# Adapter layers rewritten with host-side layouts, three-pass products and streamed weights, page copies issued by Pool

## Chip, cores and metric

The kernel runs on one core of a Trainium2 chip. The metric is the device time of one execution in microseconds; of several executions the median counts.

## The reference

Four residual layers follow each other on x, eight sequences of 128 tokens with 512 features, all in float32:

```python
x = x + L0(x)   # x W^T + 2 * sum over the top 2 of 8 experts: gate * (x A_e^T) B_e^T
x = x + L1(x)   # gated feed-forward, 512 -> 1376 -> 512, with a rank-16 adapter per sequence on gate, up and down
x = x + L2(x)   # x W^T + b + 2 * (x A) B, one of 32 adapters per sequence
x = x + L3(x)   # attention: 32 query and 8 key heads of 128, rope, RMS norm, 512 cached keys per sequence
```

Layer 0's router adds 5.0 to the logit of the sequence's own expert, takes the top two and weighs them by a softmax. The adapters of layers 1 and 2 are chosen by an index per sequence. Layer 3 reads its cached keys and values through a table of 16 pages of 32 tokens per sequence (64 pages in all, of 256 KB with all heads, keys and values), masks the cache beyond the sequence's length, and has positions that start at that length.

## The kernel before

`build` (L67) calls four stages, each a block of five engine programs that start and end together at a barrier: `layer0` (L98), `layers12` (L451), `attention_setup` (L660) and `attention` (L769). Activations of the first three stages are kept transposed: features on the 128 partitions, four chunks of 128 features, 1024 tokens in two halves of 512.

**layer0** brings x, the weights of all adapter layers and their adapters into SBUF and turns each of them on PE (`transpose_groups`, L301, products with the identity), since the host hands them over in the reference's layouts. ACT and DVE copy the turned groups out of PSUM by turns (`copy_out`, L357). SP loads a ring of eight raw blocks (L256). Pool gathers the sequences' adapter rows: for each sequence an index is loaded from DRAM into a register (L277, L291), and six or two copies are issued (L282 to L287, L292, L293). The router's logits are full-precision products (L338); DVE finds the top two and the gates in a chain of dependent small operations (L397 to L422). `linear` (L321) does the products of layer 0 in full precision.

**layers12** keeps all weights turned in SBUF. Gate, up and down products run as three passes in float32r: a value is split into a high part (a cast on ACT) and a low part (value minus high, on DVE), and PE adds high x high, high x low and low x high (`product`, L507). The weights of gate and up are split block by block in two slots, `w_split`. The ranks (L516), their closing products (L538, L555), the ranks of the down adapter (L544) and the whole of layer 2 (L566, L567) are full-precision products. `own_rows` (L608) masks ranks to the own sequence. Beside this SP copies the pages that the block table names from DRAM to DRAM into `kv_scratch`, 128 copies of 256 KB: each loads its page number from the SBUF tile `pages` into a register (L498) and is issued from SP (L499). SP has no other work in this stage, and ends it with a wait for all copies (L501).

**attention_setup** turns x back for the residual (`acc`, L706, L714), splits x (L712 on ACT, L731 on Pool), makes the rope tables and masks (DVE L750 to L766, ACT L717, Pool L722 to L738), and SP stores both to DRAM, x as `x_scratch` (L695), tables and masks as `row_scratch` (L699), and waits for all stores.

**attention** runs 64 units, 8 key heads by 8 sequences, as a software pipeline over `SLOTS`: SP loads x, row tables, keys and values of a unit from the scratch tensors, and PE does scores, projections and values in three passes. `wait_weights` and the split of the first head's weights (L1138, L1291) stand at its start.

Of the kernel before, what the change touches and what calls it, by code (L numbers as in the profile page):

```python
# [15 lines left out]
P = 128  # L16
# [5 lines left out]
F = 1376  # L22
FC = (F + P - 1) // P
FR = F - (FC - 1) * P
FG = F // R
# [14 lines left out]
K_ID, K_BM, K_IO, K_E, K_FR, K_P, K_END = 0, 128, 136, 648, 656, 720, 721  # L40
# [4 lines left out]
KPAGE = PSIZE * DH  # L45


def constants():


    k = np.zeros((P, K_END), np.float32)
    k[:, K_ID:K_BM] = np.eye(P)
    k[:, K_BM:K_IO] = np.arange(P)[:, None] // R == np.arange(NB)[None]
# [3 lines left out]
    k[:, K_P] = np.arange(P)  # L57
    return k
# [8 lines left out]
def build(nc, a, out):  # L67

    with ExitStack() as ctx:
# [4 lines left out]
        ints = sb("ints", [P, 2, NB], i32)  # L74
        acc = sb("acc", [P, NB, D])


        rope_w = sb("rope_w", [P, 2, 2, DH])
# [4 lines left out]
        with ExitStack() as early:  # L83
            def early_sb(name, shape):
                return early.enter_context(nc.sbuf_tensor(name, shape, fp32))
            xT = early_sb("xT", [P, C, NT])
            with ExitStack() as middle:

                shapes = {"w2T": [C, D], "wgT": [C, F], "wuT": [C, F], "wdT": [FC, D], "agT": [C, P], "auT": [C, P], "adT": [FC, P],
                          "a2T": [C, P], "bgT": [F], "buT": [F], "bdT": [D], "b2R": [D], "bias2": [C]}  # L90
                weights = [middle.enter_context(nc.sbuf_tensor(name, [P] + shape, fp32)) for name, shape in shapes.items()]
                layer0(nc, a, const, xT, acc, ints, rope_w, banks, weights)
                layers12(nc, a, const, xT, acc, banks, weights, kv_scratch)
            attention_setup(nc, const, xT, ints, rope_w, banks, acc, x_scratch, row_scratch)
        attention(nc, a, out, const, banks, acc, x_scratch, row_scratch, kv_scratch)


def layer0(nc, a, const, xT_b, acc, ints, rope_w, banks, weights):  # L98

    w2T, wgT, wuT, wdT, agT, auT, adT, a2T, bgT, buT, bdT, b2R, bias2 = weights  # L100
    ident = const[:, K_ID:K_BM]

    def bank(n):
        return banks[:, n, :]

    with ExitStack() as ctx:
        def sb(name, shape, dt=fp32):
            return ctx.enter_context(nc.sbuf_tensor(name, shape, dt))

        def sem(name):  # L110
            return ctx.enter_context(nc.semaphore(name))

        xT_a = acc[:, :, :].rearrange("p b d -> p (b d)").rearrange("p (c t) -> p c t", c=C)
        RAW = 8
        raw = sb("raw", [P, RAW, C, P])
        w0T = sb("w0T", [P, C, D])
        wrT = sb("wrT", [P, C, E])
        a0T = sb("a0T", [P, C, P])
        b0T = sb("b0T", [P, D])
        rank_act = sb("rank_act", [P, 2, HALF * 2])  # L120

        area = sb("area", [P, 2 * D + F + 2 * NB * 256 + D + 64])
        o = 0
        ag_raw = area[:, o:o + D]; o += D
        au_raw = area[:, o:o + D]; o += D
        ad_raw = area[:, o:o + F]; o += F
        bg_raw = area[:, o:o + NB * 256].rearrange("p (b s r) -> p b s r", b=NB, s=R); o += NB * 256
        bu_raw = area[:, o:o + NB * 256].rearrange("p (b s r) -> p b s r", b=NB, s=R); o += NB * 256
        bd_raw = area[:, o:o + D].rearrange("p (b s r) -> p b s r", b=NB, s=4)

        logit = sb("logit", [P, NB, E])
        top = sb("top", [P, NB, E])
        topi = sb("topi", [P, NB, E], u32)
        rt = sb("rt", [P, 6, NB, E])
        gate16 = rank_act[:, 1, :].rearrange("p (t e r) -> p t e r", t=NB, e=E)

        flat_wdT = wdT[:, :, :].rearrange("p f d -> p (f d)")
        b0_sorted = flat_wdT[:, 0:D].rearrange("p (s b r) -> p s b r", b=NB, r=R)  # L140
        bd_sorted = flat_wdT[:, D:2 * D].rearrange("p (s b r) -> p s b r", b=NB, r=R)
        bg_sorted = flat_wdT[:, 2 * D:2 * D + NB * 256].rearrange("p (s b r) -> p s b r", b=NB, r=R)
        bu_sorted = flat_wdT[:, 2 * D + NB * 256:2 * D + 2 * NB * 256].rearrange("p (s b r) -> p s b r", b=NB, r=R)
        sorted_rows = {"b0": b0_sorted, "bd": bd_sorted, "bg": bg_sorted, "bu": bu_sorted}


        b0_in_order, b_in_order = sem("b0_in_order"), sem("b_in_order")
        consts_in, small_in = sem("consts_in"), sem("small_in")
        raw_in = [sem(f"raw_in{s}") for s in range(RAW)]
        gath_in, adapters2_in = sem("gath_in"), sem("adapters2_in")  # L150
        tr_filled = [sem("tr_filled0"), sem("tr_filled1")]
        tr_evac = [sem("tr_evac0"), sem("tr_evac1")]
        dve_step = sem("dve_step")
        router_in, router_exp, gates_ready = sem("router_in"), sem("router_exp"), sem("gates_ready")
        router_d = sem("router_d")
        gateT_filled, gateT_evac = sem("gateT_filled"), sem("gateT_evac")
        rank_filled, rank_evac = sem("rank_filled"), sem("rank_evac")
        lin_filled, lin_evac = sem("lin_filled"), sem("lin_evac")


        def rows(src, n, m=P):
            return src[n * P:n * P + m, :]

        def blockwise(dst, n, m=P):
            return dst[:, :, n * P:n * P + m]

        groups = []
        for t in range(NB):
            groups.append(("x", t))
        for n in range(C):  # L170
            groups.append(("w0", n))
        groups += [("a0", 0), ("wr", 0)]
        END0 = len(groups)
        for n in range(FC):
            groups += [("wg", n), ("wu", n)]
        groups += [("w2", n) for n in range(C)]
        groups.append(("b0", 0))
        GATHERS = len(groups)
        groups += [("ag", 0), ("au", 0)] + [("bg", n) for n in range(4)] + [("bu", n) for n in range(4)]
        groups += [("ad", n) for n in range(3)] + [("bd", 0)]  # L180
        for n in range(FC):
            groups.append(("wd", n))
        END1 = len(groups)

        ring = {}
        for g, (kind, n) in enumerate(groups):
            if kind not in ("ag", "au", "bg", "bu", "ad", "bd"):
                ring[g] = len(ring)
        ring_groups = {v: k for k, v in ring.items()}

        def fr(n):
            return P if n < FC - 1 else FR

        def load_of(g):

            kind, n = groups[g]
            s = raw[:, ring[g] % RAW, :, :]
            flat = s.rearrange("p c t -> p (c t)")
            if kind == "x":
                return flat, a["x"][n, :, :]  # L200
            if kind == "w0":
                return flat, rows(a["L0_cond_W"], n)
            if kind == "w2":
                return flat, rows(a["L2_cond_W"], n)
            if kind == "a0":
                return flat, a["L0_cond_A"].rearrange("e r d -> (e r) d")
            if kind == "b0":
                return s.rearrange("p c t -> p (c t)").rearrange("p (e k) -> p e k", e=E), \
                    a["L0_cond_B"].rearrange("e (g s) r -> g e (s r)", s=4)
            if kind == "wr":  # L210
                return flat[0:E, :], a["L0_cond_Wr"]
            if kind in ("wg", "wu"):
                return flat[0:fr(n), :], rows(a["L1_cond_W_gate" if kind == "wg" else "L1_cond_W_up"], n, fr(n))
            if kind == "wd":
                return s[:, :, 0:fr(n)], a["L1_cond_W_down"].rearrange("(c p) f -> p c f", p=P)[:, :, n * P:n * P + fr(n)]

        def transposes_of(g):

            kind, n = groups[g]
            b = banks[:, g % 2, :]  # L220
            if g in ring:
                s = raw[:, ring[g] % RAW, :, :]
            if kind in ("x", "w0", "w2", "a0", "wr", "wg", "wu", "ag", "au"):
# [3 lines left out]
                if src is None:  # L227
                    src = s.rearrange("p c t -> p (c t)")
# [38 lines left out]
        def _(pool):  # L267
# [8 lines left out]
            for b in range(NB):  # L276
# [3 lines left out]
                def row(name):  # L280
                    return a[name][0][bass.ds(k, 1)].rearrange("o r d -> (o r) d")
# [1068 lines left out]
```

## Time and profile before

| | us |
|---|---|
| median of three runs | 1592.86 (1590.73 to 1593.39) |
| the profiled execution | 1592.39 |
| its span, first to last instruction | 1590.7 |
| PE busy | 1495.1 (94%) |
| PE weight loads | 1212.5 (76%) |
| DVE / ACT / Pool busy | 891.9 / 899.9 / 814.0 |

The profile is of one execution. Matmuls are pipelined, so the sum of their durations is more than the time that they take; the distance of their starts is what one costs in a stream. PE's clock is told as the granted share of 2.4 GHz; its two levels are 1.2 and 2.4 GHz.

### The profile page before, as it was taken

What the parts mean: (1) busy time and instruction counts of PE and PEld (TensorE: products, weight loads), DVE (VectorE), ACT (ScalarE), POOL (GpSimd) and SP (SyncE); (2) the same over time, 40 slices, a digit from 0 to 9 for tenths busy, and PEclk for the clock granted to TensorE, in tenths of its full rate; (3) what the DMA queues carried; (4) which work ended last, traced back from release to release, by engine and by line L of the source; (5) the groups of instructions that cost most, each with busy time, mean ns of one, the idle gap of its engine ahead of it and who ended that gap; (6) DMA issues with size and microseconds to landing.
All of it is one profiled execution on the core that took longest, in us unless ns stands there. A gap on an engine that the chain in (4) does not pass through costs nothing.

```text
span 1590.7 us, 24392 instructions
## 1 busy us (share of the span) xinstructions
PE 1495.1 (94%) x7931; PEld 1212.5 (76%) x7931; DVE 891.9 (56%) x1883; ACT 899.9 (57%) x2298; POOL 814.0 (51%) x1006
## 2 busy tenths in 40 slices
PE   7799999999925999999999999999999999999996
PEld 5545766766314888888888888888888888888884
DVE  2423233223163667666676676766766667667664
ACT  1312222222024677777777777777777777777673
POOL 5400000000064666767767766676676676776661
PEclk7899999999966999999999999999999999999999
DMA  7804555500056334434434344344443443443321
GB/s 202 211 20 133 178 174 177 178 7 0 0 216 198 109 111 137 117 97 131 124 109 120 122 124 117 112 124 116 127 122 103 125 130 104 124 124 111 97 70 54
DMA packets 193850, 189.06 MB, mean 119 GB/s; under 512 B 142345, under 2 KB 147466, under 8 KB 191682
## 3 DMA queue, kind: packets, MB, share of 16 engines
q1 hardware_dynamic: 191266, 183.99, 38.5%
q0 software_dynamic: 2464, 3.57, 1.0%
q8 instruction: 63, 1.03, 0.3%
q14 instruction: 57, 0.47, 0.1%
HBM read 176.51 MB, written 44.56 MB: 139 GB/s over the span
## 4 chain that ended last, share of the span: by engine, by line
PE 66%; DVE 1%; DMA 1%; ACT 0%; POOL 0%; issue 0%; SPq 0%; POOLq 0%; DVEq 0%
PE banks L925 19%; PE banks L927 18%; PE banks L926 18%; PE banks L987 9%; PE banks L1009 2%; DMA w_raw<-in_L_cond_weights 1%; PE banks L1010 0%; DVE probs L1246 0%; DVE pT L1268 0%; DVE probs L1261 0%; ACT pT L1078 0%; DVE w L1238 0%; ACT w L1097 0%; POOL roped L1182 0%; DVE oT L1289 0%
## 5 line engine op out<-in xcount | busy, mean ns | idle before, releaser
L1268 DVE TENSOR_TENSOR pT<-banks,pT 128x512 fp32r<-128x512 f32 x320 | 221.3, 692 | 228.6 <-ACT pT L1078 228.6
L1078 ACT CAST pT<-banks 128x512 fp32r<-128x512 f32 x320 | 187.8, 587 | 186.8 <-PE banks L987 178.8
L1246 DVE CUSTOM_DVE_ANT_0 probs<-banks,row,factor 128x640 f32<-128x640 f32 x256 | 221.2, 883 | 95.8 <-PE banks L927 92.3
L1042 ACT ACTIVATE probs<-probs,stat 128x640 f32<-128x640 f32 x256 | 211.9, 829 | 90.1 <-DVE stat L1246 90.1
L925 PE MATMUL banks<-w,xb 128*128 128x512 f32 (+1 forms) x512 | 196.6, 384 | 40.0 <-DVE w L1238 38.0
L987 PE MATMUL banks<-const,probs 128*128 128x128 f32 x1280 | 192.4, 273 | 3.1 <-DVE probs L1261 3.1
L987 PEld LDWEIGHTS banks<-const,probs 128*128 128x128 f32 x1280 | 154.4, 140 | 51.4 <-DVE probs L1261 16.8
L722 POOL TENSOR_SCALAR rope_w<-rope_w 128x64 f32<-128x64 f32 x1 | 0.4, 431 | 365.0 <-POOLq L467 365.0
L927 PE MATMUL banks<-w,xb 128*128 128x512 f32 (+1 forms) x512 | 174.9, 342 | 0.0
L926 PE MATMUL banks<-w,xb 128*128 128x512 f32 (+1 forms) x512 | 174.6, 341 | 0.0
L925 PE MATMUL banks<-kT,qT 128*128 128x320 f32 x512 | 160.6, 314 | 5.0 <-DVE qT L1283 4.7
L927 PE MATMUL banks<-kT,qT 128*128 128x320 f32 x512 | 158.9, 310 | 0.0
L926 PE MATMUL banks<-kT,qT 128*128 128x320 f32 x512 | 158.4, 309 | 0.0
L1182 POOL TENSOR_TENSOR roped<-q_new,row 128x512 f32<-128x512 f32 x64 | 84.8, 1325 | 119.5 <-ACT q_new L1105 115.3
L1261 DVE TENSOR_SCALAR probs<-probs,sums 128x640 f32<-128x640 f32 x256 | 136.4, 554 | 2.3
L1195 POOL TENSOR_TENSOR roped<-kv_new,row 128x128 f32<-128x128 f32 x64 | 39.5, 617 | 190.7 <-ACT kv_new L1053 190.7
L925 PE MATMUL banks<-pT,v 128*128 128x512 f32 x320 | 132.0, 413 | 3.5 <-DVE pT L1268 3.5
L925 PEld LDWEIGHTS banks<-w,xb 128*128 128x128 f32 x512 | 98.1, 192 | 42.2 <-issue 37.9
L927 PE MATMUL banks<-pT,v 128*128 128x512 f32 x320 | 126.8, 396 | 0.0
L926 PE MATMUL banks<-pT,v 128*128 128x512 f32 x320 | 125.5, 392 | 0.0
L925 PEld LDWEIGHTS banks<-kT,qT 128*128 128x128 f32 x512 | 96.6, 189 | 17.8 <-issue 17.4
L927 PEld LDWEIGHTS banks<-w,xb 128*128 128x128 f32 x512 | 97.7, 191 | 11.5
(204 smaller groups left out, 3595.5 us busy)
## 6 DMA issues: line engine op xcount, KB each, us to landing
row<-row_scratch SPq DMA_DIRECT2D x64, 576.0 KB, 3.7
kv_scratch<-in_L_cond_kv_pages SPq DMA_DIRECT2D x128, 256.0 KB, 2.9
xb<-x_scratch SPq DMA_DIRECT2D x64, 512.0 KB, 4.6
w_raw<-in_L_cond_weights SPq DMA_DIRECT2D x80, 256.0 KB, 3.0
k_raw<-kv_scratch SPq DMA_DIRECT2D x64, 256.0 KB, 3.3
v_raw<-kv_scratch SPq DMA_DIRECT2D x64, 256.0 KB, 2.7
row_scratch<-rows SPq DMA_DIRECT2D x8, 576.0 KB, 3.0
x_scratch<-xs SPq DMA_DIRECT2D x8, 512.0 KB, 2.6
```

Source lines behind the costliest of these rows:

```text
L925: pe.matmul(dst, w[0], x[0], start=start, stop=False)
L926: pe.matmul(dst, w[0], x[1], start=False, stop=False)
L927: return pe.matmul(dst, w[1], x[0], start=False, stop=stop)
L987: last = pe.transpose(PT[g % 2][:, h * T:(h + 1) * T], probs[:, h, c * P:(c + 1) * P], ident)
L1009: pe.transpose(QT[:, h * T:(h + 1) * T], roped[:, h, :], ident)
L1042: nc.scalar.activation(probs[:, h, :], probs[:, h, :], ACT.Exp, bias=stat[:, h:h + 1], scale=-1.0, accum_out=sums[:, 0, h:h + 1]).then_inc ...
L1078: nc.scalar.copy(pT[g % 2][:, 0, :], PT[g % 2]).then_inc(pt_hi, 1)
L1182: nc.gpsimd.tensor_tensor(roped[:, 0:REP, :], q_new[:, :, :], whole(0), ALU.mult)
L1195: nc.gpsimd.tensor_tensor(roped[:, REP, :], k, tab[:, DH:2 * DH], ALU.mult)
L1246: nc.vector.tensor_tensor_reduce(out=probs[:, h, :].rearrange("p (n k) -> p n k", n=2), in0=score_pair(h), in1=row[u % 2][:, 4 * DH:ROW].r ...
L1261: nc.vector.tensor_scalar(probs[:, h, :], probs[:, h, :], sums[:, 1, h:h + 1], None, ALU.mult).then_inc(scaled, 1)
L1268: nc.vector.tensor_tensor(pT[g % 2][:, 1, :], PT[g % 2], pT[g % 2][:, 0, :].bitcast(fp32), ALU.subtract).then_inc(pt_lo, 1)
```

## The change

The host now hands over x, weights and adapters in the layouts that the products read, padded to 11 whole blocks of 128 for the feed-forward, so all transposes of the adapter layers are gone. Weights of layers 0, 1 and 2 come as blocks of 128x512 (256 KB), in the order `STREAM` in which they are used; layer 1's are streamed twice, once for each half of the tokens. A ring of four raw blocks and one of six split blocks stand between SP's loads and PE. All products of layers 0, 1 and 2 are three-pass products; for two of the low-rank ones the three passes are folded into the stacked rows of one or two. The adapters are loaded on SP's queue, with index loads from SBUF, between the weight blocks (`load_adapters`, `load_pair`, `load_rank_rows`). The row tables are made and stored in `layer0`, x is split and stored in `layers12`, and `attention` turns x back at its start. `attention_setup` is gone. Pool issues the page copies; its program in `layers12` is little else. The loops of attention over its units are the same. Cut to its core:

```diff
-def layer0(nc, a, const, xT_b, acc, ints, rope_w, banks, weights):
+AW = P + E
+A_ROW = 2 * C * R + FC * R
+RAW, SPLIT = 4, 6
+STREAM = list(range(C)) + 2 * list(range(C, C + 3 * FC)) + list(range(C + 3 * FC, 2 * C + 3 * FC))
...
+def load_block(sp, t, a, s):
+    sp.dma_start(t.w_raw[:, s % RAW, :], a["linear_weights"][STREAM[s]]).then_inc(t.w_in[s % RAW], 16)
...
+def load_rank_rows(sp, t, a, name, at, half, max_val):
+    for b in range(4):
+        k = sp.value_load(t.index[0:1, at + 4 * half + b:at + 4 * half + b + 1], min_val=0, max_val=max_val)
+        for g in range(2):
+            sp.dma_start(t.bo_raw[64 * g + R * b:64 * g + R * (b + 1), :], a[name][bass.ds(k, 1)].rearrange("o r d -> (o r) d")).then_inc(t.bo_in, 16)
...
+def product(pe, dst, w, x, start, stop):
+    pe.matmul(dst, w[0], x[0], start=start, stop=False)
+    pe.matmul(dst, w[0], x[1], start=False, stop=False)
+    return pe.matmul(dst, w[1], x[0], start=False, stop=stop)
...
+def block_hi(nc, act, t, s):
+    act.wait_ge(t.w_in[s % RAW], 16 * (s // RAW + 1))
+    return nc.scalar.copy(t.w[:, s % SPLIT, 0, :], t.w_raw[:, s % RAW, :])
...
+def block_lo(nc, dve, t, s):
+    dve.wait_ge(t.w_hi, s + 1)
+    return nc.vector.tensor_tensor(t.w[:, s % SPLIT, 1, :], t.w_raw[:, s % RAW, :], t.w[:, s % SPLIT, 0, :].bitcast(fp32), ALU.subtract)
...
 layer0, sync:
+            sp.dma_start(xT[:, :, 0:HALF], a["x"][0]).then_inc(x_in[0], 16)
+            sp.dma_start(aw_raw[:, :, :], a["L0_cond_A_Wr"]).then_inc(aw_in, 16)
...
+            sp.dma_start(xT[:, :, HALF:NT], a["x"][1]).then_inc(x_in[1], 16)
+            for s in range(C):
+                load_block(sp, t, a, s)
...
+            load_adapters(sp, t, a, 0)
+            for m in range(4):
+                load_pair(sp, t, a, m, pair_raw(m))
+            for s in range(C, C + RAW):
+                sp.wait_ge(w0_lo, s - RAW + 1)
+                load_block(sp, t, a, s)
...
+            for b in range(NB):
+                sp.wait_ge(row_made, b + 1)
+                sp.dma_start(row_scratch[b], rows[:, b % 2, :]).then_inc(row_stored[b % 2], 16)
 layer0, tensor:
+                for c in range(C):
+                    last = product(pe, bank(5 + n // 3)[:, n % 3 * AW:(n % 3 + 1) * AW], [tile(i, n)[:, c, :] for i in range(2)],
+                                   [aw[:, i, c, :] for i in range(2)], c == 0, c == C - 1)
...
 layers12, sync:
-                    sp.dma_start(kv_scratch[bass.ds(b, 1), :, :, n, :].rearrange("o k h (i f) -> (o k h) i f", i=2),
-                                 a["L3_cond_kv_pages"][bass.ds(page, 1)].rearrange("o k h (i f) -> (o k h) i f", i=2)).then_inc(pages_copied, 16)
+            for s in range(C + RAW, len(STREAM)):
+                sp.wait_ge(t.w_lo, s - RAW - C + 1)
+                load_block(sp, t, a, s)
...
+                if s == gate_block(0, 5, 0):
+                    for b in range(NB):
+                        k = sp.value_load(t.index[0:1, NB + b:NB + b + 1], min_val=0, max_val=31)
+                        sp.dma_start(t.a2_raw[:, b, :, :], a["L2_cond_lora_As"][bass.ds(k, 1)].rearrange("o p (c r) -> (o p) c r", r=R)).then_inc(t.a2_in, 16)
+                if s == gate_block(0, 6, 0):
+                    load_rank_rows(sp, t, a, "L1_cond_B_down", 0, 0, 15)
+                if s in (down_block(0, 2), down_block(0, 4), down_block(0, 6), down_block(0, 8)):
+                    m = 4 + (s - down_block(0, 2)) // 2
+                    sp.wait_ge(t.b_ready, m)
+                    load_pair(sp, t, a, m, t.b_raw)
+                if s == gate_block(1, 1, 0):
+                    sp.wait_ge(t.bo_lo, 2)
+                    load_rank_rows(sp, t, a, "L1_cond_B_down", 0, 1, 15)
...
+            for b in range(NB):
+                sp.wait_ge(t.xs_lo, 4 * C + (b // 4 + 1) * C)
+                sp.dma_start(x_scratch[b].rearrange("p (k c t) -> p k c t", k=2, c=C),
+                             t.xs[b // 4][:, :, :, b % 4 * T:(b % 4 + 1) * T].bitcast(fp32)).then_inc(x_stored, 16)
 layers12, gpsimd:
+            for at in range(NB * NPP):
+                b, n = divmod(at, NPP)
+                page = pool.value_load(t.index[0:1, 2 * NB + at:2 * NB + at + 1], min_val=0, max_val=PAGES - 1)
+                pool.dma_start(kv_scratch[b:b + 1, :, :, n, :].rearrange("o k h (i f) -> (o k h) i f", i=2),
+                               a["L3_cond_kv_pages"][bass.ds(page, 1)].rearrange("o k h (i f) -> (o k h) i f", i=2)).then_inc(pages_copied, 16)
+            pool.wait_ge(rank_filled, 4)
+            pool.memset(a2[:, :, :, 2, :].bitcast(fp32), 0.0).then_inc(a2_zero, 1)
+            pool.wait_ge(pages_copied, 16 * NB * NPP)
 layers12, tensor:
+            def down(half, n):
+                step = half * FC + n
+                pe.wait_ge(act_lo, step + 1)
+                if n == 0:
...
+                    pe.wait_ge(act_made, step + FC)
...
 attention, tensor:
+            for n in range(NB):
+                if n == NB - 1:
+                    pe.wait_ge(acc_copied, 1)
+                for c in range(C):
+                    last = pe.transpose(bank(1 + n % 7)[:, c * P:(c + 1) * P], xT[:, c, n * T:(n + 1) * T], ident)
+                last.then_inc(acc_turned, 1)
 attention, scalar:
-            for i in range(6):
-                weights_hi(i)
+            for n in range(NB):
+                act.wait_ge(acc_turned, n + 1)
+                nc.scalar.copy(acc[:, n, :], bank(1 + n % 7)).then_inc(acc_copied, 1)
+                if n >= 2:
+                    weights_hi(n - 2)
```

## Rows read from the trace of the kernel before

**Rows 1.** Engines by stage: span, busy us (instructions), granted clock, DMA share, GB/s
```profile
core 0: us, PE busy (x) PEld busy (x) DVE busy (x) ACT busy (x) POOL busy (x), PEclk, DMA share, GB/s
0.00:40.00 40.00, 31.02 (x130) 24.00 (x131) 9.42 (x45) 5.60 (x9) 22.29 (x45) 0.79 0.75 202
0.00:124.80 124.80, 104.10 (x431) 67.29 (x431) 35.90 (x85) 25.11 (x38) 39.16 (x73) 0.86 0.52 138
124.80:443.90 319.10, 306.48 (x1068) 201.09 (x1068) 97.84 (x160) 69.18 (x113) 0.00 (x0) 0.99 0.34 106
443.90:478.90 35.00, 3.69 (x32) 3.48 (x32) 24.47 (x29) 9.51 (x18) 27.72 (x30) 0.61 0.63 255
515.00:1590.70 1075.70, 1060.75 (x6323) 924.76 (x6323) 719.61 (x1585) 778.14 (x2082) 732.08 (x885) 1.00 0.39 114
127.50:320.00 192.50, 186.08 (x682) 129.30 (x682) 62.96 (x102) 47.32 (x77) 0.00 (x0) 0.98 0.57 175
```

**Rows 2.** PE's longest wait: us in total, times, longest
```profile
PE banks L925 <- DVE w L1238: 38.0, 2, 36.9
```

**Rows 3.** Timeline of PE: start, us, engine, line, operation
```profile
142.07 0.39 PE L510 MATMUL banks<-xs,w_split 128*128 128x512 f32 x1
142.30 0.39 PE L511 MATMUL banks<-xs,w_split 128*128 128x512 f32 x1
142.53 1.02 PE L538 MATMUL banks<-rank_act,buT 128*128 128x512 f32 x2
...
812.22 0.28 PE L926 MATMUL banks<-w,xb 128*128 128x256 f32 x1
812.33 0.28 PE L927 MATMUL banks<-w,xb 128*128 128x256 f32 x1
```

**Rows 4.** Page copies on SP: duration ns (min/median/max); KB, us to landing
```profile
L498 SPq TENSOR_LOAD <-pages x128: 263/267/480, 126.4 to 316.6; - x128
...
L499 SPq DMA_DIRECT2D kv_scratch<-in_L_cond_kv_pages x128: 520/527/697, 127.5 to 317.3; - x128
...
kv_scratch<-in_L_cond_kv_pages SPq DMA_DIRECT2D x128, 256.0 KB, 2.9
```

**Rows 5.** Timeline of DVE: ends of the router's chain, and two angle steps
```profile
33.02 0.22 DVE L404 SCALAR_TENSOR_TENSOR logit<-rt,banks 128x64 f32<-128x64 f32 x1 [12.42 <-PE banks L338]
...
37.80 0.69 DVE L422 COPY rank_act<-rt 128x1024 f32<-128x1024 f32 x1
...
446.95 0.69 DVE L759 SCALAR_TENSOR_TENSOR trig<-turns,angle 128x512 f32<-128x512 f32 x1
...
458.78 1.63 DVE L760 SCALAR_TENSOR_TENSOR trig<-turns,trig 128x512 f32<-128x512 f32 x1
```

**Rows 6.** DMA issues of layer 1's gate weights, KB, us to landing
```profile
raw<-in_L_cond_W_gate SPq DMA_DIRECT2D x10, 256.0 KB, 6.0
```

**Rows 7.** Pool: index load from DRAM (ns), and timeline of its gathers
```profile
L277 POOLq TENSOR_LOAD <-in_itok_B x8: 480/490/2099, 6.8 to 45.6; - x8
...
36.67 0.51 POOL L282 DMA_DIRECT2D area<-in_L_cond_A_gate  x1 [1.88 <-issue]
37.18 0.49 POOL L283 DMA_DIRECT2D area<-in_L_cond_A_up  x1
37.76 0.82 POOL L284 DMA_DIRECT2D area<-in_L_cond_A_down  x1
```

**Rows 8.** Timeline from layer 2's end to attention's first product
```profile
443.16 0.75 DVE L656 SCALAR_TENSOR_TENSOR xT<-banks,bias,acc 128x512 f32<-128x512 f32 x1 [3.54 <-PE banks L567]
...
449.52 10.69 SPq L695 DMA_DIRECT2D x_scratch<-xs  x8
...
464.87 10.94 SPq L699 DMA_DIRECT2D row_scratch<-rows  x8
...
479.00 0.32 SPq L870 DMA_DIRECT2D xb<-x_scratch  x1
...
484.82 0.77 PE L925 MATMUL banks<-w,xb 128*128 128x512 f32 x1 [36.89 <-DVE w L1238]
```

More of the change, by code:

```diff
@@ L83, in build @@
         with ExitStack() as early:
[L84 to L93, printed above, removed]
@@ new lines, in rank_rows_hi, with rank_rows_lo, adapters_hi @@
+def rank_rows_hi(nc, act, t, n):
+    act.wait_ge(t.bo_in, 16 + 128 * n)
+    nc.scalar.copy(t.bo[:, 0, :], t.bo_raw[:, :]).then_inc(t.bo_hi, 1)
+def rank_rows_lo(nc, dve, t, n):
+    dve.wait_ge(t.bo_hi, n + 1)
+    nc.vector.tensor_tensor(t.bo[:, 1, :], t.bo_raw[:, :], t.bo[:, 0, :].bitcast(fp32), ALU.subtract).then_inc(t.bo_lo, 1)
+def adapters_hi(nc, act, t, half):
+    act.wait_ge(t.a_in, 64 * (half + 1))
+    for b in range(4):
+        raw = t.a_raw[:, b, 0:2 * C * R].rearrange("p (m o r) -> p m o r", o=1, r=R).to_broadcast([P, 2 * C, 3, R])
+        last = nc.scalar.copy(t.a[:, 0, :, :, b, :].rearrange("p k c (g r) -> p (k c) g r", r=R), raw)
+    last.then_inc(t.a_hi, 1)
@@ new lines, in adapters_lo, with down_adapters_hi @@
+def adapters_lo(nc, dve, t, half):
+    dve.wait_ge(t.a_hi, half + 1)
+    for b in range(4):
+        raw = t.a_raw[:, b, 0:2 * C * R].rearrange("p (m o r) -> p m o r", o=1, r=R).to_broadcast([P, 2 * C, 3, R])
+        last = nc.vector.tensor_tensor(t.a[:, 1, :, :, b, :].rearrange("p k c (g r) -> p (k c) g r", r=R), raw,
+                                       t.a[:, 0, :, :, b, :].rearrange("p k c (g r) -> p (k c) g r", r=R).bitcast(fp32), ALU.subtract)
+    last.then_inc(t.a_lo, 1)
+def down_adapters_hi(nc, act, t, half):
+    act.wait_ge(t.a_in, 64 * (half + 1))
+    nc.scalar.copy(t.ad[:, :, 1, :, :], t.a_raw[:, :, 2 * C * R:A_ROW].rearrange("p b (n r) -> p n b r", r=R)).then_inc(t.ad_hi, 1)
@@ new lines, in down_adapters_lo, with pair_hi, pair_ready @@
+def down_adapters_lo(nc, dve, t, half):
+    dve.wait_ge(t.ad_hi, half + 1)
+    nc.vector.tensor_tensor(t.ad[:, :, 0, :, :], t.a_raw[:, :, 2 * C * R:A_ROW].rearrange("p b (n r) -> p n b r", r=R),
+                            t.ad[:, :, 1, :, :].bitcast(fp32), ALU.subtract).then_inc(t.ad_lo, 1)
+def pair_hi(nc, act, t, m, raw):
+    act.wait_ge(t.b_in, 128 if m < 4 else 32 * (m + 1))
+    nc.scalar.copy(t.b[:, m // 2 % 2, m % 2, :], raw).then_inc(t.b_hi, 1)
+def pair_ready(nc, dve, t, const, m, raw):
+    dve.wait_ge(t.b_hi, m + 1)
+    own = t.b[:, m // 2 % 2, m % 2, :]
+    nc.vector.scalar_tensor_tensor(own, own.bitcast(fp32), const[0:6 * R, K_BS:K_BS + 1], raw, ALU.mult, ALU.add).then_inc(t.b_ready, 1)
@@ L696, in _ @@
-            for b in range(NB):
-                sp.wait_ge(tables, b + 1)
-                sp.wait_ge(masks, b + 1)
-                sp.dma_start(row_scratch[b], rows[:, b, :]).then_inc(stored, 16)
-            sp.wait_ge(stored, 2 * 16 * NB)
+            sp.dma_start(xT[:, :, 0:HALF], a["x"][0]).then_inc(x_in[0], 16)
+            sp.dma_start(aw_raw[:, :, :], a["L0_cond_A_Wr"]).then_inc(aw_in, 16)
+            sp.dma_start(t.index[:, 0:NB], a["itok_B_2_6"].rearrange("(o b) -> o b", o=1)).then_inc(t.index_in, 16)
@@ L702, in _, with linear @@
+            sp.wait_ge(row_stored[0], 16 * NB // 2)
+            sp.wait_ge(row_stored[1], 16 * NB // 2)
         @block.tensor
         def _(pe):
-            for t in range(NB):
+            def linear(half, o):
                 for c in range(C):
-                    last = pe.transpose(bank(t)[:, c * P:(c + 1) * P], xT[:, c, t * T:(t + 1) * T], ident)
-                last.then_inc(x_filled, 1)
+                    product(pe, bank(4 * half + o), [t.w[:, o, i, c * P:(c + 1) * P] for i in range(2)],
+                            [t.xs[half][:, i, c, :] for i in range(2)], c == 0, False)
@@ new lines, in _ @@
+            for o in range(C):
+                pe.wait_ge(w0_lo, o + 1)
+                linear(0, o)
+            pe.wait_ge(found_copied, 3)
+            linear(1, 2)
+            linear(1, 3)
+            for n in range(NB):
+                pe.wait_ge(gated_ready, n // 4 + 1)
+                last = pe.transpose(bank(4 + n // 4)[:, n % 4 * T:(n % 4 + 1) * T], gated[:, n, :], ident)
+                if n % 4 == 3:
+                    last.then_inc(gatedT_filled, 1)
+            pe.wait_ge(t.bo_lo, 1)
@@ L709, in _ @@
+            for half in range(2):
+                pe.wait_ge(rank_lo, half + 1)
+                if half:
+                    linear(1, 0)
+                    linear(1, 1)
+                for o in range(C):
+                    close(half, o)
         @block.scalar
         def _(act):
-            for t in range(NB):
-                nc.scalar.copy(xs[:, t, 0, :, :], xT[:, :, t * T:(t + 1) * T]).then_inc(x_hi, 1)
-                act.wait_ge(x_filled, t + 1)
-                nc.scalar.copy(acc[:, t, :], bank(t)).then_inc(x_evac, 1)
+            act.dma_start(const[:, :], a["shape_constants"]).then_inc(const_in, 16)
@@ new lines, in _ @@
+            for n in range(NB):
+                if n % 4 == 0:
+                    act.wait_ge(x_in[n // 4], 16)
+                nc.scalar.copy(tile(0, n), xT[:, :, n * T:(n + 1) * T]).then_inc(x_hi, 1)
+            for s in range(C):
+                block_hi(nc, act, t, s).then_inc(t.w_hi, 1)
+            for k in range(3):
+                act.wait_ge(found_filled, min(3 * k + 3, NB))
+                n = min(3, NB - 3 * k)
+                nc.scalar.copy(found[:, 3 * k:3 * k + n, :].rearrange("p t f -> p (t f)"), bank(5 + k)[:, 0:n * AW]).then_inc(found_copied, 1)
@@ L717, in _ @@
                 nc.scalar.activation(trig[:, k, :, :], trig[:, k, :, :], ACT.Sin).then_inc(waves, 1)
+            act.wait_ge(router_d, 1)
+            nc.scalar.activation(rt[:, 0, :, 1], rt[:, 0, :, 0], ACT.Exp).then_inc(router_exp, 1)
+            adapters_hi(nc, act, t, 0)
+            for m in range(2):
+                pair_hi(nc, act, t, m, pair_raw(m))
+            for half in range(2):
+                act.wait_ge(gatedT_filled, half + 1)
+                nc.scalar.copy(rankT[:, 0, half * HALF:(half + 1) * HALF], bank(4 + half)).then_inc(rank_hi, 1)
+            down_adapters_hi(nc, act, t, 0)
+            for s in range(C, SPLIT):
+                block_hi(nc, act, t, s).then_inc(t.w_hi, 1)
+            for m in range(2, 4):
+                pair_hi(nc, act, t, m, pair_raw(m))
+            for c in range(C):
+                act.wait_ge(t.x_new, c + 1)
+                nc.scalar.copy(t.xs[0][:, 0, c, :], xT[:, c, 0:HALF]).then_inc(t.xs_hi, 1)
         @block.gpsimd
@@ new lines, in _ @@
+            link(nc.vector.tensor_tensor(rt[:, 1, :, :], rt[:, 3, :, :], rt[:, 4, :, :], ALU.add))
+            for half in range(2):
+                for m in range(4 * half, 4 * half + 4):
+                    last = nc.vector.tensor_tensor(gated[:, m, :].rearrange("p (e r) -> p e r", e=E), found[:, m, 0:P].rearrange("p (e r) -> p e r", e=E),
+                                                   rt[:, 1, m, :].rearrange("p (e o) -> p e o", o=1).to_broadcast([P, E, R]), ALU.mult)
+                last.then_inc(gated_ready, 1)
@@ L771, in attention @@
+def attention(nc, a, out, const, xT, banks, x_scratch, row_scratch, kv_scratch):
     ident = const[:, K_ID:K_BM]
```

1024 lines of the change are left out of this document (518 added, 506 removed).

## Prediction

> **What bounds the kernel now.** I cut the span into stages first, since a share over the whole hides four stages with different limits [rows 1]. Layer 0 takes 124.8 us, layers 1 and 2 take 319.1, the setup of attention 35.0, and attention the rest. In attention PE is busy for 1060.75 of 1075.70 us, and the change leaves that loop as it is, so all that can move lies in front of it. In layers 1 and 2 PE is busy for 306.48 of 319.1 us: the products bound them. In layer 0 PE is at 104.10 of 124.8 with a clock of 0.86: transposes and full-precision products. In the setup PE does 3.69 us of work, and its waits end with one of 36.9 us [rows 2]: there stores bound.
>
> Then the price of a product. In the timeline the split passes of 128x512 start 0.23 us apart (142.07, 142.30, 142.53); a full-precision product of that size is two records, 1.02 us together [rows 3]. So three split passes, 0.69 us, replace 0.86 us (1.02 less the 0.16 by which a pass's 0.39 exceeds its pitch). Passes of 256 columns start 0.11 to 0.12 us apart [rows 3]; I use 0.118.
>
> **The sum, part by part.**
>
> Layer 0. Before it can multiply, the new code needs 1.05 MB of x, 0.36 MB of constants and 0.28 MB of router and adapter rows. At 202 GB/s, the rate of the first 40 us [rows 1], and with the 2.9 us that a 256 KB copy takes to land [rows 4], that is 11 us; splits on ACT, Pool and DVE add 3. The 96 products of 136 columns have no row. The nearest, 256 columns, gives 0.118 each, 11 us; 0.23, as for 512 columns, gives 22; I take the first, as the nearer row. Six of the eight linear blocks follow (72 passes, 16.5 us), to about 43 us. The router's chain on DVE took 33.02 to 38.49, 5.5 us [rows 5]. Beside it now run Pool's row tables, and where Pool read SBUF a DVE operation of 0.69 us took 1.63 [rows 5], so up to 13 us. It starts after 16 angle steps of 0.7 us on DVE, at about 32 to 38; ranks are ready at 48, and 11 us of closing products and two blocks follow. DVE then splits adapters and x, to 67 us. From the side of the transfers: x, weights, adapters, B rows and row tables make 12.6 MB, 62 us at 202 GB/s. I take **67 us**, with 60 and 80 as ends. Gain: 58.
>
> Layers 1 and 2, on PE. For each half: 48 rank passes of 256 columns, 5.7 us; 22 blocks of 12 passes, 60.7; 44 closings of 256, 5.2; 11 times 14 passes for down, 35.4; 12 closings, 2.8. Two halves: 219.6. Layer 2: 136 passes of 512, 31.3. Together 251, plus 1.3 for the barrier. Before, the same counting gives 301 for a stage of 319.1 [rows 1], so 18 were lost to waits. I charge **14**: two waits of 1.7 for the last activation, two of 1 to 2 for the down ranks, 2 at the 1.2 GHz level after the barrier, and 6 for SP. SP's queue now holds index loads and small transfers between the weight blocks: eight layer-2 adapters at the 1.5 us that one indexed copy took on SP (189.8 us from first to last of 128 [rows 4]) are 12 us; eight rank rows with four index loads are 8. Loads run four raw blocks ahead, 11 us of products at 2.76 each, and one lands in 3 to 6 us [rows 4, 6], so each such group can leave PE waiting some 3 us. The ends are 6 and 30. ACT and DVE need some 2.5 and 2.8 us of the 6 us that a step of two blocks takes, and stay hidden. Layers 1 and 2: 266 us instead of 319. Gain: 53.
>
> The page copies, moved from SP to Pool. On SP they were bound by issue, not by transfer: 1.49 us apart, each landing in 2.9 [rows 4]. Of the 1.49, 0.53 is the issue and 0.96 the index load and its register work. Pool's issue took 0.49 to 0.51 us [rows 7]. Its index load came from DRAM and left 1.88 us idle [rows 7]; from SBUF I take SP's 0.96, as the same load (0.27 us against 0.49 [rows 4, 7]) from the nearer source. So 1.47 us each, 188 us for 128; the bounds are 0.5 (64 us, the load hidden) and 2.7 with waits on DVE (0.82 + 1.88), 346 us. All but the last hide behind the 266 us of products. Behind them on Pool stands one clearing of a tile for which PE's layer-2 ranks wait, then the wait for all copies; if that cover goes, those ranks and attention's barrier wait.
>
> A rule speaks against this move. In the trace a Pool issue that met a DVE copy of 0.69 us (37.80) took 0.82 instead of 0.49 us, and ended just behind the copy [rows 5, 7]. With one whole split in front of each page the copies would take 128 x 2.16, 276 us, ending at 345. The Trainium skill, "SBUF — State Buffer", section "SBUF: two separate sides", says that GpSimd can't write its descriptors while certain DVE operations hold a port that the two share, and tells one to issue from ACT or SP. The trace agrees on one issue; by its own figure of about 3.1 us for an overlapped transfer an estimate would be 397 us of copies.
>
> The setup. Its operations are spread into the earlier stages. Before, from the last bias addition (443.16) to the first load of attention (479.00) went 35.8 us, eight stores of x from 449.52 and eight of the rows from 464.87 [rows 8]. Now the rows and half of x are stored early; after the last product come addition, copy and difference (2.4 us) and four stores, 2.1 MB at the 255 GB/s of that stage [rows 1], 8.2, plus 2.6 to issue and land. That is **13 us**, 10 to 16 as ends. Gain: 22.
>
> Attention. Eight tiles are turned at its start and copied by ACT, eight times 0.6 us between the first weight splits. It waited 5.8 us for those weights (479.00 to 484.82 [rows 8]), so most of this is free; I charge 1 us, the bounds are 0 and 5.
>
> The sum: attention starts at 67 + 1 + 265 + 13 + 1 = 347 instead of 479, 132 us earlier with the 1 us charged. The profiled execution took 1592.39 us, 1.7 over its span and 0.5 below the median of 1592.86: **1460**. What a measurement here can tell from no change is about 0.2%, 3 us.
>
> **The rivals.**
>
> *Copies starve the weights.* Pages at 175 GB/s took 0.57 of the DMA engines [rows 1]. At 202 GB/s for a share of 0.75, the 0.43 left carries 116 GB/s; in half 0 weights, adapters and B rows ask for 109. For: 6% of margin. Against: a load lands in 6.0 us even in a full queue [rows 6], inside the 11 us of lookahead. If landing doubles to 12 us, a raw slot turns in 14 with its split, four slots give a block each 3.5 us instead of 2.76, and for 190 us PE does 150 us of work: 1500.
>
> *Pool's index load stays slow.* At 2.7 us a page the copies end at 68 + 346 = 414, attention starts at 417: 1530. For: 1.88 us before each gather [rows 7]. Against: that index lay in DRAM.
>
> *DVE shuts Pool out, and the kernel is slower.* DVE's differences come in runs of three of 0.69 us. If each page waits for a whole run, the pitch is 1.47 + 2.07 = 3.54 us, the copies take 453, attention starts at 524: 1638. It decides from (479 - 71)/128 = 3.2 us a page. For: the 0.82. Against: Pool's next issue there came in time, and DVE is busy for only half of each step. [...]
>
> *The change doesn't shorten the front* (the router's chain and DVE's splits give back all of it): layer 0 would have to take 200 us; no row supports it.
>
> **How the numbers follow.** Forecast 0.71; starved weights 0.14; slow Pool index 0.10; shut out 0.04; no gain 0.01. The forecast alone runs from 1441 (layer 0 at 60, 6 us of waits, a tail of 10, no cost in attention) to 1496 (80, 30, 16, 5). The range goes down to 1430, where the 12.6 MB of layer 0 pass at the setup's 255 GB/s in 49 us; it takes in the first rival up to 1512 and leaves out the others, with the tails about 2 in 10. Faster: 0.95. Same: 0.01. Slower: 0.04.
>
> **What would show it.** Right: the layer-0 barrier near 67 us, layers 1 and 2 with PE above 90% at full clock, Pool's copies 1.4 to 1.8 us apart and ended by about 290 us, the first load of attention near 346, attention's loop still some 1076 us. Wrong: PE waiting for the differences of weights behind DMA landings of over 11 us (starved); Pool still issuing when PE has ended layer 2 (slow index, or shut out, by whether DVE is busy in the gaps); layer 0 past 80 us with PE idle behind DVE's router chain.

## The result, and the profile after

The changed kernel takes 1485.87 us (median of four, 1483.5 to 1487.61), the kernel before 1591.8 beside it: a ratio of 0.9335, 95% interval 0.9316 to 0.9354. That is faster, 106 us less, inside the range and 26 us above the forecast of 1460. The profiled execution took 1485.98 us, 1.7 over its span of 1484.3.

Cut into stages as [rows 1] were, the span of after reads (layer 0; layers 1 and 2 in five pieces; the stores of x; attention):

```profile
core 0: us, PE busy (x) PEld busy (x) DVE busy (x) ACT busy (x) POOL busy (x), PEclk, DMA share, GB/s
0.00:78.40 78.40, 50.87 (x224) 44.98 (x224) 47.07 (x94) 26.02 (x40) 47.83 (x41) 0.93 0.52 163
78.40:150.00 71.60, 70.50 (x345) 60.00 (x346) 35.20 (x58) 28.25 (x51) 30.45 (x62) 0.98 0.92 313
150.00:200.00 50.00, 41.67 (x167) 32.48 (x165) 17.40 (x21) 14.77 (x21) 21.40 (x44) 0.93 0.95 340
200.00:250.00 50.00, 40.71 (x200) 34.74 (x201) 21.59 (x38) 14.30 (x26) 11.23 (x23) 0.86 0.57 193
250.00:300.00 50.00, 48.39 (x225) 40.11 (x224) 22.04 (x35) 19.06 (x35) 0.00 (x0) 1.00 0.31 96
300.00:357.40 57.40, 57.40 (x250) 46.41 (x248) 23.07 (x42) 12.63 (x21) 0.00 (x0) 1.00 0.21 60
357.40:370.30 12.90, 0.20 (x2) 0.04 (x1) 3.38 (x6) 1.47 (x3) 0.05 (x1) 0.67 0.59 163
370.30:1484.30 1114.00, 1089.12 (x6432) 947.67 (x6432) 733.83 (x1610) 800.69 (x2137) 745.12 (x903) 0.99 0.40 116
```

Set against the sum: layer 0 takes 78.4 us (67 forecast), layers 1 and 2 take 279.0 (266), the stores 12.9 (13), attention 1114.0 where it was 1111.7 before (1 more forecast). So the 26 us are 11.4 of layer 0, 13 of layers 1 and 2, and 1.3 of attention. PE keeps up from 78 to 150 and from 250 to 357; the hole lies between 150 and 250, with PE at 82.4 of 100 us and the clock at 0.93 and 0.86.

PE's waits from the barrier on, to be held against the 36.9 of [rows 2] (us in total, times, longest):

```profile
PE banks L162 <- PEq L244: 13.2, 1, 13.2
PE banks L1151 <- PEq L520: 12.7, 1, 12.7
PE banks L162 <- DVE rank_d L829: 10.5, 1, 10.5
PE banks L162 <- DVE lw L176: 6.4, 3, 4.4
...
PE banks L627 <- DVE act_new L812: 3.2, 2, 1.6
```

The 13.2 is PE at layer 0's barrier and the 12.7 the stores of x. Two groups lie in layers 1 and 2 that the forecast had not at this size: 10.5 for the down ranks and 6.4 for weight splits. The 2 x 1.6 for the last activation are as forecast (1.7 each).

**Layer 0.** The 136-column products and the 512-column passes behind them, in PE's timeline (start, us):

```profile
14.19 0.41 PE L162 MATMUL banks<-aw,xs 128*128 128x136 f32 x1
14.40 0.41 PE L163 MATMUL banks<-aw,xs 128*128 128x136 f32 x1
...
34.56 0.63 PE L163 MATMUL banks<-xs,lw 128*128 128x512 f32 x1
34.98 0.63 PE L164 MATMUL banks<-xs,lw 128*128 128x512 f32 x1
...
37.51 0.39 PE L164 MATMUL banks<-xs,lw 128*128 128x512 f32 x1
37.74 0.39 PE L162 MATMUL banks<-xs,lw 128*128 128x512 f32 x1
```

The narrow ones go 0.213 us apart: 96 take 20.5 us, near the bound of 22 that [rows 3] gave and not the 11 of the sum. The passes behind them start 0.43 us apart until 37.1, then 0.23, the pitch of [rows 3]. So the engine was at its 1.2 GHz level here until 37 us. The windows view gives a granted clock of 1.00 from 13 to 34 us, but that is no measurement: the trace's records of the clock begin only at 37.4 us, at the higher level, and ahead of the first record the view reads 1.00. They begin where the pitch changes.

Pool in the first 80 us, by groups (busy us, mean ns, idle before):

```profile
L422 POOL TENSOR_TENSOR rows<-trig,rope_w 128x256 f32<-128x256 f32 x16 | 19.4, 1233 | 16.7 <-issue 16.2
L424 POOL TENSOR_SCALAR rows<-const,lens 128x512 f32<-128x512 f32 x8 | 16.8, 2105 | 0.6
```

The end of the layer in the timeline of Pool, SP, DVE and ACT:

```profile
73.21 2.00 POOL L424 TENSOR_SCALAR rows<-const,lens 128x512 f32<-128x512 f32 x1
75.23 0.32 SPq L310 DMA_DIRECT2D row_scratch<-rows  x1
78.48 0.81 SPq L133 DMA_DIRECT2D lw_raw<-in_linear_weights  x2
78.52 1.89 DVE L840 TENSOR_TENSOR xT<-banks,xT 128x512 f32<-128x512 f32 x3 [9.53 <-PEq L244]
79.98 0.76 POOL L776 DMA_DIRECT2D kv_scratch<-in_L_cond_kv_pages  x1 [4.78 <-issue]
```

Pool begins its row tables at 37.8 and works 37 us on them; the last mask ends at 75.2, its store has landed at 78.4. At that barrier DVE had been idle for 9.5 us, ACT for 13.3 and PE for 13.2: nobody but Pool ends layer 0.

**Page copies**, Pool's group from 80 to 230 us:

```profile
L776 POOL DMA_DIRECT2D kv_scratch<-in_L_cond_kv_pages x128 | 62.5, 489 | 86.7 <-issue 86.7
```

They land in 4.5 us (median), against the 2.9 of [rows 4], and start 1.13 us apart (79.98 to 223.98 for 127 steps): 0.49 for the issue and some 0.64 between, against the 1.47 forecast. All 128 are issued by 224.5 us, far ahead of the last product.

**The hole at 150 to 250 us.** The chain of B rows for the second half, on SP, ACT and DVE, and the rank rows on SP:

```profile
159.36 1.45 SPq L142 DMA_DIRECT2D b_raw<-in_L_cond_B_gate_up  x2
160.85 0.90 SPq L133 DMA_DIRECT2D lw_raw<-in_linear_weights  x2
...
166.89 1.37 ACT L226 CAST b_stack<-b_raw 96x1408 fp32r<-96x1408 f32 x1 [8.95 <-DMA b_raw<-in_L_cond_B_gate_up]
168.29 1.68 DVE L233 SCALAR_TENSOR_TENSOR b_stack<-b_stack,const,b_raw 96x1408 fp32r<-96x1408 f32 x1 [8.47 <-ACT b_stack L226]
170.70 1.44 SPq L142 DMA_DIRECT2D b_raw<-in_L_cond_B_gate_up  x2
...
193.56 5.40 SPq L157 DMA_DIRECT2D bo_raw<-in_L_cond_B_down  x8
```

Four pairs go through one raw tile. SP may load the next only when DVE has finished with the last, so a turn is 11.3 us (159.36 to 170.70), and between two turns SP issues two weight blocks, enough for some 6.4 us of down products. ACT meanwhile stands in order in front of a pair that hasn't landed (8.95 us), with weight splits queued behind it. Once the pairs are through, eight rank-row transfers hold SP for another 5.4 us, ahead of the first gate blocks of the second half.

### The profile page after: what moved, and what is told of

The parts are those of the page before. It is cut to its first block, busy times and chain, and to the rows that moved or that the text cites. A ratio compares the mean times of both kernels' runs of the same rounds, so it can differ in the third digit from the quotient of the medians.

```text
span 1484.3 us, 24142 instructions
## 1 busy us (share of the span) xinstructions
PE 1398.9 (94%) x7836; PEld 1206.4 (81%) x7836; DVE 903.6 (61%) x1903; ACT 917.2 (62%) x2333; POOL 856.1 (58%) x1073
## 4 chain that ended last, share of the span: by engine, by line
PE 71%; DVE 1%; DMA 1%; ACT 1%; POOL 0%; issue 0%; SPq 0%; POOLq 0%; DVEq 0%
PE banks L1060 20%; PE banks L1061 20%; PE banks L1062 20%; PE banks L1122 9%; PE banks L1144 2%; DMA w_raw<-in_L_cond_weights 1%; PE banks L1145 0%; DVE probs L1392 0%; DVE pT L1414 0%; DVE probs L1407 0%; ACT pT L1221 0%; ACT w L1240 0%; DVE w L1384 0%; POOL roped L1328 0%; DVE oT L1437 0%
## 5 line engine op out<-in xcount | busy, mean ns | idle before, releaser
L776 POOL DMA_DIRECT2D kv_scratch<-in_L_cond_kv_pages x128 | 62.5, 489 | 86.7 <-issue 86.7
```

The lines of the kernel that those rows point to most:

```text
L776: pool.dma_start(kv_scratch[b:b + 1, :, :, n, :].rearrange("o k h (i f) -> (o k h) i f", i=2), a["L3_cond_kv_pages"][bass.ds(page, 1)].rea ...
```

## The experiments

The theories: the excess of layers 1 and 2 is a chain of waits through SP's queue (A), or the page copies take the transfers from the weights (B, the first rival). Layer 0's excess is Pool's tables, and the narrow products' price is the clock. Each ratio is to the kernel before on the same chip (1590.7 to 1590.9 us).

**Two raw tiles for the B rows.** The second half's pairs take turns in them (`pair_raw`), and SP waits for the pair before the last.

```diff
-                    sp.wait_ge(t.b_ready, m)
-                    load_pair(sp, t, a, m, t.b_raw)
+                    sp.wait_ge(t.b_ready, max(m - 1, 4))
+                    load_pair(sp, t, a, m, pair_raw(m))
```

> One more raw tile for the B rows of half 1 (two in turn, each with its own semaphore), so that SP waits only for the pair before last. Theory A (the chain: load of a pair, cast on ACT, difference on DVE, then the next load, with weight blocks queued on SP behind each wait) expects PE's waits of 4.4, 1.2 and 10.5 us in the down products of half 0 to go, with some 5 us of half clock behind them: 1486 to about 1466 us. Theory B (the page copies fill the DMA engines, and the weight blocks starve whatever the order of the loads) expects the waits to stay: within 5 us of 1486.

1469.17 us, ratio 0.9225 (0.9205 to 0.9245). The three waits for weight splits are gone, and the one for down ranks fell from 10.5 to 5.3 us, with all copies still there:

```profile
PE banks L163 <- DVE rank_d L837: 5.3, 1, 5.3
```

That is 3 us above theory A's number, and far from B's.

**Copies only after the first half of layer 1.**

```diff
+            pool.wait_ge(t.x_new, 3 * C)
             for at in range(NB * NPP):
```

> Pool starts the page copies only after half 0 of layer 1 has been added to x. Both theories expect the waits of half 0 to shrink: B to nothing, A to a remainder, as a pair still goes around load, ACT, DVE in some 7 us where two down steps take 6.4. In half 1, which loads no B rows, A expects no waits beside the copies, B expects new ones of 10 us or more. The copies, 128 at 1.13 us, end near 360 and set the start of attention: about 1480 by A, 1490 or more by B.

1509.0 us, 0.948 (0.9464 to 0.9497): slower than after, which neither theory had. PE's waits of this run:

```profile
PE banks L655 <- POOL a_stack L780: 30.5, 1, 30.5
...
PE banks L162 <- DVE rank_d L830: 8.0, 1, 8.0
PE banks L627 <- DVE act_new L813: 3.2, 2, 1.6
PE banks L162 <- DVE lw L176: 2.3, 1, 2.3
```

The 30.5 us are layer 2's ranks waiting for the one clearing that stands behind the pages in Pool's queue, the cover that the prediction named. The rest decides the question: the first half, without one copy beside it, still waits 8.0 and 2.3 us, and the second half, beside the copies, waits for nothing but the activation. So the chain makes some 10 us by itself. The copies add to it by lengthening the landings (a pair lands in 3.9 us here, 5.8 in after).

**Copies paced**, two for each split weight block.

```diff
                 b, n = divmod(at, NPP)
+                pool.wait_ge(t.w_lo, 2 + at // 2)
```

> Pool issues two page copies for each weight block that has been split, so the copies spread over layer 1. DMA share in layer 1 falls from 0.95 to about 0.7. B expects all 16 us of waits and the clock loss to go: about 1464. A expects a pair's landing to fall from 7 to 9 us to 4 to 6 and its turn from 11.3 to 8 or 9 us, so half of the waits stay: about 1475.

1480.79 us, 0.9308 (0.9288 to 0.9328). The waits are 8.1 for the down ranks and 5.1 for the splits, 4 us less than after; a pair lands in 4.2 us. A smooth flow helps a little, less than either theory said and nearer to A; the chain stays.

**Copies back on SP**, two behind each weight block, with the rest of the rewrite kept.

```diff
             for s in range(first, len(STREAM)):
...
                 load_block(sp, t, a, s)
+                for at in range((s - first) * NB * NPP // blocks, (s - first + 1) * NB * NPP // blocks):
+                    copy_page(at)
```

> The page copies back on SP, two behind each weight block. If the move to Pool is worth something, SP's issue binds: a block with two copies is 0.5 + 2 x 1.5 = 3.5 us, where PE takes 2.8 to 2.9 a block, so layers 1 and 2 become 40 us longer: about 1525. The rival, SP has room for them as the loads run four blocks ahead: within 5 us of 1486.

1501.33 us, 0.9435 (0.9417 to 0.9453), between the two: against this order of issues, Pool's queue is worth 15 us of the 106. The waits for splits are 13.2 us in seven, the longest for the down ranks 15.6.

**Narrow products made wider**, 240 columns instead of 136, the added ones zeros.

```diff
-        aw = sb("aw", [P, 2, C, AW], fp32r)
+        aw = sb("aw", [P, 2, C, 240], fp32r)
```

> The 96 products of layer 0 that are 136 columns wide go 0.213 us apart in the changed kernel. Here each is 240 columns wide (the added columns are zeros, and are not read). Theory A, a price per product that does not depend on the columns (the weight load, at the clock's lower level): the pitch stays within 0.01 of 0.213 us and the whole kernel within 3 us of 1486. Theory B, a price per column: the pitch goes to 0.37 to 0.39 us, the stream lasts 36 us instead of 20, PE ends layer 0 some 16 us later than the 65 us of now, and the kernel takes 1490 to 1502 us.

1479.58 us, 0.9305 (0.9279 to 0.9331): 6 us less than after, though each product has more to do. Two pairs from PE's timeline:

```profile
14.95 0.41 PE L163 MATMUL banks<-aw,xs 128*128 128x240 f32 x1
15.17 0.41 PE L164 MATMUL banks<-aw,xs 128*128 128x240 f32 x1
...
17.07 0.27 PE L164 MATMUL banks<-aw,xs 128*128 128x240 f32 x1
17.18 0.27 PE L162 MATMUL banks<-aw,xs 128*128 128x240 f32 x1
```

At first they go 0.213 us apart, exactly as with 136 columns; from 16.3 us on 0.112, and there the records of the clock begin, at the higher level. (PE then waits 2 us for the second half of x; from 23.2 to 26.6 us the granted clock is 0.50 and the pitch 0.213 once more.) Theory B, a price per column, is out. A is right that the columns don't matter, and wrong that the pitch stays: it has two values, a factor of 1.9 apart, and this stream reached the lower one within 3 us. Layer 0 ended at 75.3.

**PE warmed with zeros** ahead of the narrow products.

```diff
+            for n in range(40):
+                pe.matmul(bank(4)[0:64, :], ...
             pe.wait_ge(aw_lo, 1)
```

> Before the 136-column products PE runs 40 products of zeros, 64 rows by 512 columns, into a bank that is written anew later; it would otherwise stand idle until 13.5 us. Theory A, the products of 136 columns are slow because PE has just begun to work and its clock is at the lower level: behind the zeros they go under 0.15 us apart, the stream takes 11 to 14 us instead of 20.5, and the 512-column passes behind it go 0.23 us apart from the first. Theory B, it is a price of these products at any clock: the pitch stays at 0.21 us and the passes behind them still start at 0.43 us. The whole kernel stays within 3 us of 1486 in both, as Pool's tables end layer 0 and start when DVE has reduced the angles, which does not wait for PE.

1482.57 us, 0.9316 (0.9289 to 0.9342). From PE's timeline:

```profile
13.54 0.27 PE L164 MATMUL banks<-aw,xs 128*128 128x136 f32 x1
13.65 0.28 PE L162 MATMUL banks<-aw,xs 128*128 128x136 f32 x1
...
22.38 0.33 PE L162 MATMUL banks<-aw,xs 128*128 128x136 f32 x1 [3.46 <-DVE xs L461]
...
24.03 0.41 PE L162 MATMUL banks<-aw,xs 128*128 128x136 f32 x1
24.24 0.41 PE L163 MATMUL banks<-aw,xs 128*128 128x136 f32 x1
```

Behind the zeros 136 columns go 0.111 us apart. After a wait of 3.5 us for the second half of x the pitch is 0.213 again, with a granted clock of 0.50 from 24 to 36 us, and the passes behind start 0.43 apart, so the stream as a whole won little. Between them the two runs settle it: these products cost 0.11 us at the higher clock and 0.213 at the lower, at 136 columns as at 240. A detail of my expectation was wrong: Pool's tables do wait for PE, through ACT, whose sine stands in its queue behind the copies of `found`. With 240 columns the tables began at 33.3 us instead of 37.8.

**Masks out of layer 0.** Pool makes and stores them after the page copies.

```diff
-                pool.tensor_scalar(rows[:, b % 2, 4 * DH:4 * DH + L], key_index, ...).then_inc(row_made, 1)
+                last.then_inc(row_made, 1)
...
+                pool.tensor_scalar(mask[:, 0:L], const[:, K_IO:K_E], t.lens[:, b:b + 1], BIG, ...)
+                pool.dma_start(row_scratch[b][:, 4 * DH:ROW], mask).then_inc(masks_stored, 16)
```

> The key masks are taken out of Pool's row tables in layer 0; Pool makes them after the page copies and stores them itself. Theory A, Pool's tables are what ends layer 0: its end moves from 78.4 us to the next that is late, DVE's last instruction at 69 us, and the kernel takes 1477 us (1475 to 1480). Theory B, something else that does not show ends it (a store, PE): the end stays within 3 us of 78 and the kernel within 3 us of 1486. The masks made later cost nothing in either, unless Pool's clearing of a2 is late behind them, which it is not placed behind.

1468.96 us, 0.923 (0.9207 to 0.9254). The first two weight blocks after the barrier, in the timeline:

```profile
66.98 0.81 SPq L134 DMA_DIRECT2D lw_raw<-in_linear_weights  x2
```

Layer 0 ends at 67.0 instead of 78.4, 11.4 us earlier, even sooner than A said; the narrow products are as slow as before. The two profiled executions differ by 15.8 us: besides the 11.4 these are 3.9 in layers 1 and 2 (2.9 less idle, where the wait for the down ranks is 7.2 instead of 10.5, and 1.0 of shorter products) and 0.5 behind them.

**Rank rows four steps later**, on top of the two raw tiles.

```diff
-                if s == gate_block(1, 1, 0):
+                if s == gate_block(1, 5, 0):
```

> As e1_pairs (two raw tiles for the rows of B), and SP loads the eight small pieces of the down rank rows of the second half four steps of gate blocks later, so that the first gate blocks of the second half are not issued behind them. e1_pairs took 1469.2 us with 5.3 us of wait left at the end of the first half. Theory A, the wait is SP's queue (the eight issues of 5.4 us ahead of the blocks whose split DVE makes before the rank): it falls to under 2 us and the kernel takes 1465 us (1463 to 1467). Theory B, the wait is the chain of the down ranks itself (four masks, a copy, a subtraction): 4 to 5.3 us stay and the kernel is within 2 us of 1469.

1464.46 us, 0.92 (0.9174 to 0.9227). The 5.3 us are gone: theory A, SP's queue.

**All three together**, and then with the wide products.

> The two raw tiles for the rows of B and the later down rank rows (e9_rows, 1464.5 us) together with the masks taken out of layer 0 (e6_masks, which ended layer 0 at 67.0 us instead of 78.4 and took 1469.0). Theory A, the two losses are separate and add: 1464.5 less the 11.5 us of layer 0, 1453 us (1450 to 1456), attention's first transposes at 338 us. Theory B, both are covers of one limit behind them (the weight blocks' transfers beside the page copies): the sum gives back 4 us or more as waits on DVE's weight splits, and the kernel takes 1457 us or more.

1449.34 us, 0.9108 (0.9093 to 0.9122). Layers 1 and 2, and a piece of them, in the windows view:

```profile
66.90:322.30 255.40, 251.29 (x1180) 208.90 (x1180) 120.13 (x194) 89.47 (x154) 88.83 (x146) 1.00 0.68 235
150.00:200.00 50.00, 50.00 (x246) 41.79 (x245) 23.89 (x38) 16.67 (x26) 21.46 (x45) 1.00 0.91 327
```

PE's waits from 67 to 320 us of the same run:

```profile
PE banks L633 <- DVE act_new L828: 3.2, 2, 1.6
PE banks L164 <- PEq L248: 1.6, 1, 1.6
PE banks L164 <- DVE lw L178: 0.8, 1, 0.8
```

The gains add, a little beyond theory A's range, and nothing behind them gives any back. From 150 to 200 us PE works without a gap at full clock beside transfers at a share of 0.91 and 327 GB/s. Here the weights are not starved.

> e10_best with the 136-column products widened to 240 columns. In e5_wide these went 0.112 us apart for two thirds of the stream (0.213 before) and PE was done with it at 29.5 us instead of 34. Theory A, with the masks gone PE ends layer 0: its end moves from 67 to 62 us and the kernel takes 4 to 6 us less than e10_best. Theory B, what ends it is DVE's chain or SP's: within 2 us of e10_best.

1444.77 us, 0.908 (0.9063 to 0.9097): layer 0 ended at 60.8 and theory A holds. This version beats both kernels, by 9.2% and by 41 us.

## Why the prediction was right, and where it missed

**What bounded the kernel** and what the rewrite removes held: attention's loop stayed, and the gain came out of layer 0, layers 1 and 2, and the setup.

**Layer 0, 67 us: missed by 11.4.** The step that failed is the sum of the layer by PE, DVE and transfers; Pool's row tables stood in it only as something that slows DVE, and their own 37 us behind the sine were never added up. The trace before had only part of the price. Of the 27.7 us that Pool is busy in the setup [rows 1], 12.6 are the rope tables (0.82 each) and 11.8 the splits of x. The masks were DVE's, in the groups of that stage (busy us, mean ns, idle before):

```profile
L766 DVE TENSOR_SCALAR rows<-const,lens 128x512 f32<-128x512 f32 x8 | 6.4, 869 | 0.0
```

At these prices tables and masks come to 19 us and, begun at 37.8, would have ended near 57 (an estimate), inside the 67. On Pool a mask took 2.1 us instead of DVE's 0.87, and a table beside it 1.23 instead of 0.82. Without the masks the layer ended at 67.0. That this is the forecast's number is luck, as two terms of the sum were off. The narrow products took 20.5 us and not 11: 11 is their price at the higher clock level (96 at 0.111), and they ran at the lower one. The bound of 22 came near for another reason, the pitch of 512 columns at the higher level. And the ranks were ready at 54.6 instead of 48, though DVE's router chain took 9.8 us of the 13 allowed. With the wide products the end is 60.8.

**Layers 1 and 2, 266 us: missed by 13.** The products were right: 251 us forecast, 251.3 busy in the run without waits. The term that was mis-sized is the 14 us of waits. After lost 27.7 us: 20.3 idle (279.0 less 258.7 busy), and 7.4 because the same products took 258.7 instead of 251.3 at the lower clock behind the gaps. That lies inside the bounds of 6 and 30, but the place was wrong. I charged SP 3 us for each group of small transfers; the cost sits in one wait of SP on DVE that turns a raw tile round in 11.3 us, and in the rank rows behind it. Undoing these two gave 16.7 and 4.7 us.

**Page copies on Pool, 1.47 us each: mis-sized, without effect.** They go 1.13 us apart and stay hidden, as argued. The mean issue beside DVE's splits is 0.489 us, so they don't hold Pool up. The rule of the Trainium skill on the shared port ("SBUF — State Buffer", "SBUF: two separate sides"), from which the prediction took an estimated 397 us, is about another kind of operation: it has GpSimd locked out of its descriptors while DVE runs in a two-port mode, as a float32 copy from SBUF to SBUF does. The trace before agrees: the 0.82 of [rows 7] met such a copy (37.80 in [rows 5]), while beside a copy out of PSUM the same issue took its usual time:

```profile
16.37 0.69 DVE L365 COPY w0T<-banks 128x512 f32<-128x512 f32 x1 [0.81 <-PE banks L314]
16.61 0.49 POOL L284 DMA_DIRECT2D area<-in_L_cond_A_down  x1
```

Beside the 128 page copies DVE ran no such copy: its operations there have two inputs or read PSUM. So the 0.82 was no price for a page beside splits, and no run here tests the rule on one. With the pages on SP, two behind each weight block, the kernel takes 15 us more.

**Tail, 13 us, and attention, 1 us:** 12.7 from the end of the last product (357.6) to the first load, and 2.3 (1114.0 less 1111.7). In the timeline:

```profile
358.30 2.49 DVE L790 TENSOR_TENSOR xs<-xT,xs 128x512 fp32r<-128x512 f32 x4
360.81 4.11 SPq L580 DMA_DIRECT2D x_scratch<-xs  x4
370.24 0.36 SPq L1005 DMA_DIRECT2D xb<-x_scratch  x1
```

The last differences end at 360.8, four stores are issued by 364.9 and landed at 370.2, as worked out against [rows 8].

**The rivals.** *Copies starve the weights*: landings do grow (3.9 to 5.8 us for a pair), and that makes the chain's turn longer, but a weight block beside the copies landed in 6.4 us (median of 38), not in over 11; the mechanism itself fell, since without the chain the same copies leave PE no wait. *Slow Pool index* and *shut out* fell with the 1.13 us. *No shorter front* fell with the 78.4.

What stays open: why PE's clock rises within 3 to 4 us in the stream of 240 columns (two traces) and in none of the eight traces whose stream of 136 columns starts without the zeros ahead, where the records begin at 37.4 us or later.

## What to carry to other kernels

Sum every engine's work in a stage, also the one that "only prepares": the last of five queues ends it. And price moved work on the engine that it moves to: a mask of 0.87 us on DVE was one of 2.1 us on Pool. When a stream feeds an engine through an in-order queue, look for the one wait in that queue that depends on the far end of the chain; a second buffer there was worth 17 us, more than any change to the transfers. A clearing or a flag queued behind a long run of copies is a trap that stays hidden only as long as the copies end first.

## What the hardware showed that I had not expected

A pass with weights of its own costs 0.11 us at the higher clock level and 0.213 at the lower one, for 136 and for 240 columns alike, so the wider product was free, and its stream reached the higher level earlier: 4.6 us less in the end. And a granted clock of 1.00 near the start of a profile can mean that nothing is on record yet: here the records begin at 37.4 us, and until then the pitch (0.43 against 0.23 us for 512 columns) tells the level.
